# More buffer slots in the FP4 block of a Flamingo-style kernel: gated products 5 for 3, grids and scales 4 for 2, split halves 3 for 2

**Profile.** The page is one execution under the profiler, slowest core; times in us unless marked ns, Lnnn a source line. Parts: engine busy times, 40 slices in busy tenths (PEclk is TensorE's granted clock), DMA queues, the critical chain, the costliest instruction groups (busy, mean ns, idle before and its releaser), DMA issues. The chain is left out here.

```text
span 1309.1 us, 24373 instructions
## 1 busy us (share of the span) xinstructions
PE 1079.2 (82%) x8430; PEld 616.9 (47%) x8430; DVE 865.4 (66%) x1639; ACT 618.1 (47%) x946; POOL 472.9 (36%) x424
## 2 busy tenths in 40 slices
PE   1558999997669998792647898999968999999995
PEld 0231333333223334371435346777754666666663
DVE  5758888874567774777544448999977455644442
ACT  3204777785206566433433348888832234433221
POOL 0048999400059000102443006888102133334342
PEclk9966999998669999896877999999997999999998
DMA  6243111100251110000000333555100144422222
GB/s 225 93 125 112 44 53 44 43 34 1 69 149 38 40 44 9 1 1 1 1 1 1 113 113 123 161 158 168 39 33 9 37 105 108 108 41 42 41 41 57
DMA packets 55872, 85.81 MB, mean 66 GB/s; under 512 B 10112, under 2 KB 37760, under 8 KB 55376
## 3 DMA queue, kind: packets, MB, share of 16 engines
q1 hardware_dynamic: 43280, 55.41, 13.5%
q0 software_dynamic: 12496, 29.10, 9.6%
HBM read 56.44 MB, written 22.71 MB: 60 GB/s over the span
## 5 line engine op out<-in xcount | busy, mean ns | idle before, releaser
L1137 DVE TENSOR_REDUCE part_max<-psum 128x1 f32<-128x512 f32 x256 | 165.2, 686 | 16.0 <-PE psum L1006 13.3
L1111 ACT ACTIVATE probs<-psum,mask_bias 128x1024 f32<-128x1024 f32 x128 | 141.8, 1114 | 45.6 <-PE psum L1015 43.6
L1006 PE MATMUL psum<-k_buf,q_buf 49*128 49x512 f16 x256 | 103.0, 420 | 21.4 <-DMA k_buf<-mask_scr 10.0
L2255 POOL DMA_INDIRECT sums_dram<-weighted_rows,rows_of x39 | 61.8, 1586 | 155.6 <-DVE weighted_rows L2466 150.7
L772 DVE TENSOR_REDUCE neg_max<-psum 128x1 f32<-128x512 f32 x128 | 84.1, 688 | 27.0 <-PE psum L654 23.6
L1015 PE MATMUL psum<-q_buf,k_buf 50*128 50x512 f16 x256 | 97.4, 394 | 1.3 <-ACT probs L1111 1.2
L2391 ACT ACTIVATE hidden_hi<-psum 128x640 f16<-128x640 f32 x47 | 33.1, 704 | 120.4 <-PE psum L2309 120.4
L2453 DVE TENSOR_TENSOR prod<-psum,silu 128x682 f32<-128x682 f32 x47 | 40.8, 869 | 69.1 <-ACT silu L2409 66.0
L186 PE MATMUL psum<-experts,slot_x_hi 128*128 x234 | 83.1, 355 | 2.7 <-issue 2.5
L1408 ACT ACTIVATE xt_hi<-psum 128x512 f16<-128x512 f32 x128 | 70.3, 595 | 29.1 <-PE psum L1370 28.9
L1038 PE MATMUL psum<-probs,v_buf 128*32 128x256 f32 x1024 | 82.5, 395 | 1.0 <-ACT probs L1111 0.6
(11 more groups left out here) (437 smaller groups left out, 2967.4 us busy)
## 6 DMA issues: line engine op xcount, KB each, us to landing
z<-in_moe POOLq DMA_DIRECT2D x18, 512.0 KB, 4.0
z<-in_moe SPq DMA_DIRECT2D x9, 512.0 KB, 3.5
k_scr<-k_t_hi SPq DMA_DIRECT2D x16, 256.0 KB
v_buf<-values SPq DMA_DIRECT2D x16, 256.0 KB, 2.4
k_buf<-k_scr SPq DMA_DIRECT2D x32, 128.0 KB, 3.0
k_scr<-k_t_lo SPq DMA_DIRECT2D x12, 256.0 KB
k_buf<-k_scr SPq DMA_DIRECT2D x32, 96.0 KB
z<-in_moe POOLq DMA_DIRECT2D x6, 468.0 KB, 3.7
```

What stands on the lines that cost most here:

```text
L1006: pe.matmul(candidate_bank(h), q_buf[rows, r % bufs, t * P:(t + 1) * P], k_buf[rows, r % bufs, c * BANK:(c + 1) * BANK], start=True, stop= ...
L1111: act.activation(probs[:, u % 4, :, :], score_banks(u), ACT.Exp, bias=bias, scale=scale).then_inc(m.probs.sem, 1)
L1137: dve.tensor_reduce(part_max[:, r % 2, h, t, c:c + 1], candidate_bank(h), AX.X, ALU.max).then_inc(m.maxed.sem, 1)
```

**Timings so far.**

| what | value |
|---|---|
| median of three runs | 1313.87 us |
| the profiled execution | 1310.78 us |
| its span | 1309.1 us |
| the block `gate_up` in it | 593.8 to 700.8 us |
| TensorE busy, 594 to 700 us | 49.0 us |
| VectorE busy, 594 to 700 us | 54.0 us |
| ScalarE busy, 594 to 700 us | 42.9 us |
| GpSimd busy, 594 to 700 us | 49.0 us |
| granted TensorE clock at 594 to 616, 616 to 634, 634 to 650, 650 to 666, 666 to 682, 682 to 700 us | 0.50, 0.97, 0.92, 0.79, 0.86, 0.50 |
| start of the gating multiplication (L1889) of tiles 0 to 7 | 617.79, 624.46, 630.45, 641.49, 651.60, 661.70, 671.81, 681.91 us |
| VectorE's five other steps of a gated tile (L1898, L1899, L1900, L1901, L1902), then L1910, L1911 | 0.89, 0.19, 0.43, 0.18, 0.88, then 0.34, 0.89 us |

**Reference program.**

```python
def fp4_quant_dequant(x):
    shape = x.shape
    xb = x.reshape(shape[:-1] + (shape[-1] // BLOCK, BLOCK))        # BLOCK = 16
    scale = jnp.max(jnp.abs(xb), axis=-1, keepdims=True) / 6.0
    scale = jnp.maximum(scale, jnp.float32(1e-12))
    xn = xb / scale
    idx = jnp.searchsorted(_MID, jnp.abs(xn))
    q = _GRID[idx] * jnp.sign(xn) * scale
    return q.reshape(shape)

def fp4_linear(x, w):
    return jnp.einsum('bsk,nk->bsn', fp4_quant_dequant(x), fp4_quant_dequant(w))

gate = fp4_linear(x, w_gate)          # x: 1024 tokens x 256, w_gate: 704 x 256
y = fp4_linear(x, w_up)
h = jax.nn.silu(gate) * y             # 1024 x 704
return fp4_linear(h, w_down)
```

**Patch.** The slot counts become variables: five slots for the gated products, four for grids and scales, three for split halves. Every index and every wait that protects a slot is moved with them; nothing is removed from or added to the arithmetic, and the order of the steps on each engine is the same. The PSUM buffers of `turned` keep two slots.

```diff
--- before.py
+++ after.py
@@ -1703,14 +1703,16 @@
     padded = chunks * P
     pairs = TT // 2
     items = pairs + TT
+
+    hid_slots, slots, split_slots = 5, 4, 3
     with ExitStack() as mem:
         def sb(name, shape, dt):
             return mem.enter_context(m.nc.sbuf_tensor(name, shape, dt))[tuple([slice(None)] * len(shape))]
 
-        hid = sb("ffn_hid", [P, 3, FFN_H], F32)
-        grid = sb("ffn_grid", [P, 2, FFN_H], BF16)
-        split = sb("ffn_split", [P, 2, 2, padded], F16)
-        amax = sb("ffn_amax", [P, 2, FFN_BLOCKS], F32)
+        hid = sb("ffn_hid", [P, hid_slots, FFN_H], F32)
+        grid = sb("ffn_grid", [P, slots, FFN_H], BF16)
+        split = sb("ffn_split", [P, split_slots, 2, padded], F16)
+        amax = sb("ffn_amax", [P, slots, FFN_BLOCKS], F32)
         inv = sb("ffn_inv", [P, FFN_BLOCKS], F32)
         shift = sb("ffn_shift", [P, TT], F32)
         stats, mv, rstd = tmp["stats"], tmp["mv"], tmp["rstd"]
@@ -1723,13 +1725,13 @@
 
             if n < pairs:
                 return z[:, 2 * n:2 * n + 2, :].rearrange("p t d -> p (t d)")
-            return hid[:, (n - pairs) % 3, :]
+            return hid[:, (n - pairs) % hid_slots, :]
 
         def blocks(view):
             return view.rearrange("p (n b) -> p n b", b=FP4_BLOCK)
 
         def grid_of(n):
-            return grid[:, n % 2, 0:width(n)]
+            return grid[:, n % slots, 0:width(n)]
 
         def turned(n, part):
             return m.psum[:, 4 + 2 * (n % 2) + part, :].bitcast(F16)
@@ -1747,12 +1749,12 @@
                             for t in range(2):
                                 at = (2 * c + t) * P
                                 ins = pe.transpose(turned(n, part)[:, at:at + P],
-                                                   split[:, n % 2, part, t * D + c * P:t * D + (c + 1) * P],
+                                                   split[:, n % split_slots, part, t * D + c * P:t * D + (c + 1) * P],
                                                    ident)
                     else:
                         for c in range(chunks):
                             ins = pe.transpose(turned(n, part)[:, c * P:(c + 1) * P],
-                                               split[:, n % 2, part, c * P:(c + 1) * P], ident)
+                                               split[:, n % split_slots, part, c * P:(c + 1) * P], ident)
                 ins.then_inc(m.turned.sem, 1)
 
             def multiply(t):
@@ -1795,17 +1797,17 @@
 
             def magnitude(n):
                 act.wait_ge(m.normed.sem, m.normed.at(n + 1))
-                if n >= 2:
-
-                    act.wait_ge(m.quantised.sem, m.quantised.at(n - 1))
+                if n >= slots:
+
+                    act.wait_ge(m.quantised.sem, m.quantised.at(n - slots + 1))
                 act.activation(grid_of(n), values(n), ACT.Abs, scale=GRID_UNIT).then_inc(m.sized.sem, 1)
 
             def high(n):
                 act.wait_ge(m.quantised.sem, m.quantised.at(n + 1))
-                if n >= 2:
-
-                    act.wait_ge(m.turned.sem, m.turned.at(n - 1))
-                act.activation(split[:, n % 2, 0, 0:width(n)], values(n), ACT.Copy)\
+                if n >= split_slots:
+
+                    act.wait_ge(m.turned.sem, m.turned.at(n - split_slots + 1))
+                act.activation(split[:, n % split_slots, 0, 0:width(n)], values(n), ACT.Copy)\
                    .then_inc(m.high_done.sem, 1)
 
             def copy(n):
@@ -1821,10 +1823,10 @@
 
             def silu(t):
                 act.wait_ge(m.products.sem, m.products.at(2 * t + 1))
-                if t >= 3:
-
-                    act.wait_ge(m.low_done.sem, m.low_done.at(pairs + t - 2))
-                act.activation(hid[:, t % 3, :].rearrange("p (s q) -> p s q", s=2), m.psum[:, 0:2, 0:half],
+                if t >= hid_slots:
+
+                    act.wait_ge(m.low_done.sem, m.low_done.at(pairs + t - hid_slots + 1))
+                act.activation(hid[:, t % hid_slots, :].rearrange("p (s q) -> p s q", s=2), m.psum[:, 0:2, 0:half],
                                ACT.Silu).then_inc(m.silued.sem, 1)
 
             deviation(0)
@@ -1879,22 +1881,22 @@
             def scale(n):
 
                 v, count = blocks(values(n)), width(n) // FP4_BLOCK
-                a, i = amax[:, n % 2, 0:count], inv[:, 0:count]
+                a, i = amax[:, n % slots, 0:count], inv[:, 0:count]
                 if n < pairs:
                     dve.wait_ge(m.act_ready.sem, m.act_ready.at(n + 1))
                 else:
                     t = n - pairs
                     dve.wait_ge(m.silued.sem, m.silued.at(t + 1))
                     dve.wait_ge(m.products.sem, m.products.at(2 * t + 2))
-                    dve.tensor_tensor(hid[:, t % 3, :].rearrange("p (s q) -> p s q", s=2),
+                    dve.tensor_tensor(hid[:, t % hid_slots, :].rearrange("p (s q) -> p s q", s=2),
                                       m.psum[:, 2:4, 0:half],
-                                      hid[:, t % 3, :].rearrange("p (s q) -> p s q", s=2),
+                                      hid[:, t % hid_slots, :].rearrange("p (s q) -> p s q", s=2),
                                       ALU.mult).then_inc(m.evacuated.sem, 1)
 
                     dve.wait_ge(m.evacuated.sem, m.evacuated.at(t + 1))
-                if n >= 2:
-
-                    dve.wait_ge(m.quantised.sem, m.quantised.at(n - 1))
+                if n >= slots:
+
+                    dve.wait_ge(m.quantised.sem, m.quantised.at(n - slots + 1))
                 step(dve, dve.tensor_reduce(a, v, AX.X, ALU.max, apply_absolute_value=True))
                 step(dve, dve.tensor_scalar(i, a, SIXTH_UP, 1e-12, ALU.mult, ALU.max))
                 step(dve, dve.reciprocal(i, i))
@@ -1927,7 +1929,7 @@
                 v, count = values(n), width(n) // FP4_BLOCK
                 pool.wait_ge(m.rounded.sem, m.rounded.at(n + 1))
                 m.pchain.step(pool, pool.tensor_tensor(v, v, grid_of(n), ALU.subtract))
-                pool.tensor_tensor(blocks(v), blocks(v), amax[:, n % 2, 0:count].unsqueeze(2)
+                pool.tensor_tensor(blocks(v), blocks(v), amax[:, n % slots, 0:count].unsqueeze(2)
                                    .to_broadcast([P, count, FP4_BLOCK]), ALU.mult)\
                     .then_inc(m.quantised.sem, 1)
 
@@ -1935,8 +1937,8 @@
 
                 pool.wait_ge(m.quantised.sem, m.quantised.at(n + 1))
                 pool.wait_ge(m.high_done.sem, m.high_done.at(n + 1))
-                pool.tensor_tensor(split[:, n % 2, 1, 0:width(n)], values(n),
-                                   split[:, n % 2, 0, 0:width(n)], ALU.subtract).then_inc(m.low_done.sem, 1)
+                pool.tensor_tensor(split[:, n % split_slots, 1, 0:width(n)], values(n),
+                                   split[:, n % split_slots, 0, 0:width(n)], ALU.subtract).then_inc(m.low_done.sem, 1)
 
             m.pchain.step(pool, pool.memset(split[:, :, :, FFN_H:], 0.0))
             settle(0)
```

**Effect.** The kernel now needs 0.91% less time.

With the change the kernel takes 1300.46 us, the median of six runs (1299.45 to 1304.64), beside 1313.17 us (1308.7 to 1318.82) before. The ratio is 0.9909 with a 95% interval of 0.988 to 0.9937: 12.7 us, or about 1%.

A forecast was written before the change was run, and what follows sets the result against it. The three slots, not an engine, were taken to bound the block. Tiles at 7.3 us in place of 10.10 end it about 16 us earlier, taken as 15 for possible half clock: 1299 us, range 1291 to 1307.

The forecast's parts named there:

- The main cause: Steady part of the block: silu waits for the low half three tiles before, three slots making 10.10 us a tile.
- The next limit: TensorE's fixed order: turn(n) stands before multiply(n), so tile t's products wait for the low half of tile t - 4.
- the period of the new ring: Steady tiles after the change: 13.8 us carries two tiles, 6.9 us each, plus 0.4 us, giving 7.3 us a tile.
- VectorE and GpSimd in each other's way: Two-operand work of both engines, now overlapping, was claimed to slow each other, adding only 0.4 us a tile.
- the bare ring: Two tiles' chain of waits: VectorE 4.77, GpSimd 4.45 and TensorE 4.6 us, together 13.8 us.
- half clock: TensorE may be at half clock for some periods; the gain was therefore taken as 15 us, not about 16.
- The tail: End of the block, after the last gating: 19 us, claimed to stay.
- The path on which the time would not have fallen: VectorE's five SBUF steps each wait out GpSimd: period up some 3 us, time about 1311 us; within 1% had 0.34.
- The extra grid and scale slots: Early in the block: they free waits of 2.5 us, mostly hidden by TensorE's first product at half clock.

**Why the prediction was right, and where its sum was off.**

The prediction was 1299 us, a gain of 15 us; the kernel took 1300.46 us beside 1313.17, a gain of 12.7 us.

**The main cause was named rightly.** Before the change each tile's silu waited for the low half of the tile three before, since the gated products had three slots; that made a ring, a closed chain of waits, of 10.10 us a tile in which each engine worked under 5 us. With the product slots raised from three to five and nothing else changed, the block took 94.64 us instead of 107.18; with the other slots raised and the products left at three it took 107.28 us. The whole change took 95.19 us, 12.0 us less than before, and the launch 12.7 us less. The gain is the product slots, and the extra slots for grids, scales and split halves added nothing that could be measured.

**The next limit was named rightly too.** The forecast said that TensorE's order would end last then, with the products of tile t behind the transposes of tile t - 4. VectorE gates tile s before it rounds tile s - 1, and GpSimd settles tile s - 1 before it makes the low half of tile s - 2; that low half lets TensorE go on to the products of tile s + 2. So the ring runs from the gating of one tile to the gating of the second tile after it, and carries two tiles where the old one carried one. VectorE's gatings waited 17.6 us for products, and silu no longer waited for a low half, where it had waited 31.5 us. With four product slots in place of five the block took 95.48 us, so depth past four is not used. With the products of the later tiles moved before the transposes it took 91.56 us, 3.6 us less, though that also kept TensorE's clock higher.

**The term that was mis-sized is the period of the new ring.** It was forecast as 7.3 us a tile: 13.8 us for two tiles with TensorE at full clock, and 0.4 us a tile for VectorE and GpSimd in each other's way. Tiles 3 to 7 took 8.1 us each ((672.81 - 640.40) / 4). The gatings ran in pairs, and TensorE stood idle for 4.87 and 5.14 us between pairs. When it came back, the granted clock was at its lower level of 1.2 GHz: the mean granted clock was 0.58 from 645.0 to 652.1 us, 12 transposes took 1.46 us and not 0.84, a matmul followed the last after 0.29 us and not 0.15, until it rose to 2.4 GHz within that tile's products. The Trainium skill, page "TensorE: Matmul & The Clock Gate", section "HAM oscillation — how this bites in real kernels", describes such bursts, each starting slow after a wait, there a wait for a DMA. The trace agrees for these two waits, which were for GpSimd, with the numbers just given.

Two turns of the ring led to the last gating, and they were long for different reasons. From the gating of tile 2 to that of tile 4 it took 16.64 us: 7.41 us instead of 4.6 from the low half to the gating, by the lower clock. Tile 5 followed tile 4 at once, 4.61 us later. From its gating to that of tile 7 it took 15.77 us: there TensorE took its 4.60 us at full clock, and VectorE 6.71 us instead of 4.77, since two small scaling steps of 0.18 and 0.19 us took 1.34 and 0.98 us beside GpSimd, 1.95 us more. The slow stretch before tile 6, 5.94 us, was not on the way to the last gating, as TensorE was idle again for 0.78 us before the transposes that tile 7 waited for. Matmuls of no use put into the two long idle times brought the 7.41 us to 4.58 and the period of tiles 5 to 7 to 7.25 us, close to the 7.3 that had been forecast, and the block to 92.09 us. They took the pairs away as well: each turn of the ring was then 14.50 us, the 13.8 us of the bare ring and 0.69 us for one held scaling step. The forecast did allow for half clock, but with 1 us; the run with the clock kept up was 3.1 us shorter, 2.1 of it by the last gating. How much of that is the clock alone and how much the even spacing that came with it was not separated.

**The tail was taken as unchanged and grew.** From the last gating to the first down product it took 20.85 us instead of 19.10. All of the growth lies ahead of GpSimd's last settling, which began 11.50 us after the last gating instead of 9.74; from its start to the down product the two kernels take 9.35 and 9.36 us. Two things delayed it. The scaling steps of the last tile took 0.74 and 0.98 us beside GpSimd, 1.35 us more than alone, so the settling before it began that much later. And GpSimd waited 0.83 us for VectorE's last rounding: this had waited 1.76 us for a grid that ScalarE writes only after the copy of an earlier item, and its first step then took 1.50 us instead of 0.34 beside GpSimd; its second took 2.09 us, but it had taken 2.08 us before the change too. Between the two, GpSimd needed 0.46 us less than before (4.55 and 5.01 us). No run took GpSimd's work away, so what these meetings cost the block by themselves stays open.

The Trainium skill, page "SBUF — State Buffer", section "Who interferes with whom", says that a scaling step (tensor_scalar) can run in a mode in which it and GpSimd shut each other out for a whole instruction, that a step with two inputs in SBUF contends with a GpSimd operation that reads SBUF, and that a reduction on this chip never does. The trace agrees: the scaling steps of 1.34 and 0.98 us ended 0.04 us behind GpSimd's operations, the rounding step with two inputs took 2.09 us in place of 0.89, and a reduction beside GpSimd kept its 0.89 us.

The sum then closes: the last gating was forecast 16.3 us earlier, measured from the start of the block, and came 13.7 us earlier (74.34 against 88.08), 2.6 us short; the tail gave back 1.75 us; 12.0 us were left. The path on which the time would not have fallen, each of VectorE's five steps waiting out a GpSimd operation, did not occur: at most two steps of a steady tile were held, and the gating and the reduction kept their 0.89 us beside GpSimd.

**What to carry to other kernels.**

Where every engine is half idle and each tile waits for a slot, count around the ring what must happen between two uses of it, and raise only the slot count on that ring: here one of the three counts carried all of a gain of 12 us. Then look for the next ring before summing, in the fixed order of each engine, and take its TensorE terms at the clock that the gaps of the new schedule will leave. A schedule whose tiles come in pairs has longer gaps than an even one of the same period.

**What had not been expected.**

The extra grid and scale slots were expected to help a little at the start, and tile 1 was indeed gated 27.71 us after the first statistics instead of 30.63. Tile 2 came no earlier (37.32 against 36.62), and from there on the tiles ran in pairs 4.6 to 5.2 us apart, with TensorE idle for about 5 us between the later pairs. With five product slots and two grid slots, tiles 3 to 7 ran 5.6 to 8.9 us apart, TensorE's idle times before the transposes of items 4 to 6 were 1.47 to 3.49 us, and these transposes took 0.84 us each; the lower clock came only for a while, from 659.2 to 662.6 us, within one tile's products. The block was 95.19 us with the extra slots and 94.64 us without them. That the pairs lose by the clock and by held steps what the start gains is inferred from these numbers and was not tested by itself.

Two held steps of VectorE in a row are held one at a time: when GpSimd's operation ended at 681.91 us VectorE's L1912 went through, GpSimd's next operation came in ahead of L1913, and L1913 waited for that as well, until 683.48 us. That the two engines take turns in this way is read from this one place.
